# Taking one subtraction per head from VectorE's queue and putting it at the head of GpSimd's

## The chip, the cores and the metric

The kernel runs on one core of a Trainium2 chip. The metric is the device time of one execution in microseconds (us), and lower is better. The kernel before took 1219.11 us (median of 3 runs, 1217.5 to 1219.23).

## The reference

The input x has 128 batch rows, 64 heads (channels) and 1024 positions. For each head the reference masks x beyond a row's length and convolves it causally with a kernel that a diagonal state-space model (S4D, 64 modes) gives. It adds a skip term and masks again. The result, 1024 wide for each (row, head), then goes through a linear layer with 8 LoRA experts of rank 16, of which each row takes two:

```
P = dtA[:, :, None] * jnp.arange(length)
K = 2.0 * einsum('hn,hnl->hl', Cs, exp(P)).real          # one kernel of 1024 taps per head
y = (irfft(rfft(u_m, n=2L) * rfft(K, n=2L))[..., :L] + u_m * D[:, None]) * mask
base = y @ W_base.T + b_base                             # 1024 x 1024
rw, sel = top_k(y @ W_router.T, 2); rw = softmax(rw)     # 8 experts
out = x + base + einsum('ter,te,eor->to', einsum('td,erd->ter', y, A), w, B) * 2.0
```

## The kernel before, in words

The kernel walks through the 64 heads. A head's 1024 positions are 8 chunks of 128, and the 128 batch rows are the other axis of every tile. Inside a chunk the convolution is a product with a Toeplitz matrix (`toep`). From chunk to chunk it goes through a state of 128 numbers per batch row: `input_product` (L973) makes each chunk's input to the state in `ps_u`, `state_step` (L755) adds them up over 7 chunks on VectorE with ScalarE's `cross_terms` (L525), and `conv` (L981) adds the Toeplitz product and the states' product in `ps_y`. `linear` (L998) multiplies the masked result with the weights, `route` (L775) picks the experts, and `lora` adds their part.

Every float32 product is made of three faster ones: an operand is rounded to a high part (`_hi`, a copy on ScalarE) and the rest is a low part (`_lo`, a subtraction of the two). For the head's input that is `u_hi` (ScalarE, L505) and `u_lo` (VectorE, `split_u` L745, 128 x 1024 elements). The low parts of the states (`low_states` L289, two halves `s_lo`), of half of y (`low_y` L295) and of the table (`low_f` L301) are subtractions on GpSimd.

Each engine runs its own list of instructions in the order in which it is written, and semaphores are the only link between the lists. There is no scheduler. The heads are pipelined. In "head i" TensorE does the linear layer of head i, between its parts the convolution of head i + 1 and the input product of head i + 2. VectorE does the state steps 3 to 6 of head i + 1, then the low part of u for i + 2, `split_g` for i + 2, the routing of head i, the masking of head i + 1, and the state steps 1 and 2 of head i + 2. GpSimd does the second half of `s_lo` of head i + 1, `low_f` of i + 2, `low_y` of i + 1, a DMA that adds the bias, and the first half of `s_lo` of i + 2. SyncE issues the loads and stores; it loads x transposed of head i + 4 once `u_lo` of head i + 2 is there (L379).

Heads go in groups of four, by their place j = 0 to 3 in the group. The group's first head (j = 0) does more: VectorE puts the `angle_step`s of the next group between its state steps (L714 to L726, and L700), ScalarE then loads a table for the sines and one for the exponential, and GpSimd multiplies `decay` (L445) at the head's start and makes `powers` and `tables` (L254, L263: 11 instructions) at its end. This happens in 15 of the 16 groups: in the first, which is written out, and in the 14 turns of the loop.

Of the kernel before, what the change touches and what calls it, by code (L numbers as in the profile page):

```python
# [7 lines left out]
F32 = mybir.dt.float32  # L8
# [3 lines left out]
ALU = mybir.AluOpType  # L12
# [14 lines left out]
def s4d_lora_ffn(nc, x, xt, lengths, prm, skip, w_all, b_base, b2, out):  # L27
# [41 lines left out]
    with ExitStack() as ctx:  # L69
# [175 lines left out]
        def i_left(i, ahead):  # L245
            return not isinstance(i, int) or i + ahead < H
# [48 lines left out]
        def low_y(engine, i, j, half):  # L295
# [2 lines left out]
            engine.tensor_tensor(y_lo[:, j % 2, c, :], ym[:, c, :], y_hi[:, j % 2, c, :].bitcast(F32),  # L298
                                 ALU.subtract).then_inc(y_lo_ready[half], 1)

        def low_f(engine, i, j):  # L301
            engine.wait_ge(gf_hi_ready, 2 * i + 2)
            engine.tensor_tensor(f_lo[:, j % 2, :], tab[:, j % UNROLL, FCOL + 1:FCOL + NPOS],
                                 f_hi[:, j % 2, :].bitcast(F32), ALU.subtract).then_inc(f_lo_ready, 1)
# [101 lines left out]
        @block.gpsimd  # L406
        def _(pool):
            count = [0]

            def link(ins):  # L410
                count[0] += 1
                ins.then_inc(pool_chain, 1)
                pool.wait_ge(pool_chain, count[0])

            def iota(dst, pattern, base=0, channel=0):
                return pool.iota(dst, pattern, base=base, channel_multiplier=channel,
                                 allow_small_or_imprecise_dtypes=True)

            pool.memset(half_pi[:], math.pi / 2).then_inc(const_ready, 1)
            iota(pos[:], [[1, NPOS]]).then_inc(const_ready, 1)  # L420
            link(pool.memset(ident[:], 0.0))
            pool.affine_select(out=ident[:], in_=ident[:], compare_op=ALU.not_equal, fill=1.0, base=0,
                               pattern=[[-1, P]], channel_multiplier=1).then_inc(const_ready, 1)
            link(pool.memset(parity[:], 0.0))
            pool.memset(signs[:, 0, :], 1.0)
            pool.memset(signs[:, 1, :], -1.0)
            iota(rank_limit[:], [[1, E]], base=3 - E).then_inc(const_ready, 1)
            link(pool.memset(lower[:], 1.0))
            pool.affine_select(out=lower[:], in_=lower[:], compare_op=ALU.is_gt, fill=0.0, base=0,
                               pattern=[[1, E], [-1, E]], channel_multiplier=0).then_inc(const_ready, 1)  # L430
            iota(chunk_pos[:], [[P, NC]], channel=1).then_inc(const_ready, 1)
            pool.wait_ge(const_ready, 6)
            link(pool.memset(parity[0:N, 0:1], 1.0))
            pool.memset(parity[N:P, 1:2], 1.0).then_inc(const_ready, 1)
            pool.wait_ge(const_ready, 7)
            pool.memset(zeros, 0.0).then_inc(zeros_ready, 1)
            pool.wait_ge(zeros_ready, 1)

            def add_bias(j):

                pool.dma_start(x_slot(j), bias_rows[:], accum_op=ALU.add).then_inc(x_biased[j], 16)

            def decay_argument(g):
                pool.wait_ge(cur_ready, g + 1)
                pool.tensor_tensor(decay[:], over_pairs(0), pos[:].unsqueeze(1).broadcast_to([P, GP, NPOS]),  # L445
                                   ALU.mult).then_inc(decay_arg, 1)

            decay_argument(0)
            low_f(pool, 0, 0)
            low_states(pool, 0, 1)  # L450
            low_f(pool, 1, 1)
            pool.wait_ge(bias_in, 16)
            pool.wait_ge(x_loaded[0], 16)
            low_states(pool, 1, 0)
            add_bias(0)

            def head(i, j, t=None):
                if j == 0 and t is not None:
                    decay_argument(t + 1)
                if i_left(i, 1):  # L460
                    low_states(pool, i + 1, 1)
                if i_left(i, 2):
                    low_f(pool, i + 2, j + 2)
                if i_left(i, 1):
                    loads = 16 * (H // UNROLL) if t is None else 16 * t + 16 + 16 * ((j + 1) // UNROLL)
                    pool.wait_ge(x_loaded[(j + 1) % UNROLL], loads)
                    low_y(pool, i + 1, j + 1, 1)
                    add_bias((j + 1) % UNROLL)
                if i_left(i, 2):
                    low_states(pool, i + 2, 0)  # L470
                if j == 0 and t is not None:
                    powers(pool, t + 1)
                    tables(pool, t + 1)

            for j in range(UNROLL):
                head(j, j, 0)
            with pool.Fori(1, H // UNROLL - 1) as t:
                for j in range(UNROLL):
                    head(UNROLL * t + j, j, t)
            for i in range(H - UNROLL, H - 1):  # L480
                head(i, i % UNROLL)
# [172 lines left out]
        def _(dve):  # L654
# [87 lines left out]
                dve.tensor_tensor(w_lo[:, u, :], unit_words(u), w_hi[:, u, :].bitcast(F32),  # L742
                                  ALU.subtract).then_inc(w_lo_ready, 1)

            def split_u(i, j):  # L745
                dve.wait_ge(u_hi_ready, i + 1)
                dve.tensor_tensor(u_lo[:, j % 2, :, :], xt_slot[:, j % 2, :, :], u_hi[:, j % 2, :, :].bitcast(F32),  # L747
                                  ALU.subtract).then_inc(u_lo_ready, 1)

            def split_g(i):  # L750
                dve.wait_ge(gf_hi_ready, 2 * i + 1)
                dve.tensor_tensor(g_lo[:], ps_h[:, 0:P], g_hi[:].bitcast(F32), ALU.subtract).then_inc(g_lo_ready, 1)
# [82 lines left out]
            for n in range(EXP_STEPS):  # L835
                exp_step(n, a_nat, HP, s[0], s[1], s[7], 1 if n < 13 else 0)
                if n == 0:
                    ts(quot, angle, 1 / (2 * math.pi), MAGIC, ALU.mult, ALU.add, 1)
                elif n == 1:
                    ts(quot, quot, -MAGIC, None, ALU.add, ALU.bypass, 1)  # L840
                elif n < 5:
                    stt(angle, quot, -(TWO_PI_1, TWO_PI_2, TWO_PI_3)[n - 2], angle, ALU.mult, ALU.add, 1)
                elif n == 5:
                    ts(angle, angle, -PI_BELOW, PI_BELOW, ALU.max, ALU.min, 1)
                elif n == 6:
                    settle(1)
                    magnitude(quot, angle).then_inc(half_angle, 1)
                    dve.wait_ge(half_angle, 1)
                    split_u(0, 0)
                    powers(dve, 0)  # L850
                elif n == 7:
                    tt(inv, mag, mag, ALU.mult, 1)
                elif n == 8:
                    tt(em1, a_im, a_im, ALU.mult, 1)
                elif n == 9:
                    tt(inv, inv, em1, ALU.add, 0)
                elif n == 10:
                    settle(1)
                    link(dve.reciprocal(inv, inv))
# [47 lines left out]
            weight_low(0)  # L907
            weight_low(1)
            weight_low(2)
            split_u(1, 1)  # L910
            dve.wait_ge(masks_ready, NC)
            mask_y(0, 0)
            mask_y(0, 1)
# [8 lines left out]
            def head(i, j, t=None):  # L922
                g = None if t is None or j != 0 else t + 1
                if i_left(i, 1):
                    for c in range(3, NV):
                        state_step(i + 1, j + 1, c, g)
                if g is not None:
                    angle_step(g, 8)
                if isinstance(i, int) and i == 0:
                    dve.wait_ge(b2_hi_ready, 1)  # L930
                    dve.scalar_tensor_tensor(out=b2_lo[:], in0=b2_words[:], scalar=SCALING, in1=b2_hi[:].bitcast(F32),
                                             op0=ALU.mult, op1=ALU.subtract).then_inc(b2_lo_ready, 1)
                if i_left(i, 2):
                    split_u(i + 2, j + 2)
                    split_g(i + 2)
                route(i)
                if i_left(i, 1):
                    mask_y(i + 1, 0)
                    mask_y(i + 1, 1)
                    low_y(dve, i + 1, j + 1, 0)  # L940
                if j == 1 and t is not None:
                    dve.wait_ge(taps_hi_ready, t + 1)
                    dve.tensor_tensor(taps_lo[:], comb[:, 0, :, FCOL:FCOL + P], taps_hi[:].bitcast(F32),
                                      ALU.subtract).then_inc(taps_lo_ready, 1)
                split_hw(i)
                if i_left(i, 2):
                    state_step(i + 2, j + 2, 1)
                    if j == 1 and t is not None:
                        split_k(t + 1)
                    state_step(i + 2, j + 2, 2)  # L950
                sum_out(i, j, 0, t)
                sum_out(i, j, 1, t)
                sum_out(i, j, 2, t)
# [216 lines left out]
```

## Time and profile before

| | before |
|---|---|
| time, median of 3 runs | 1219.11 us |
| the profiled execution: its own time, its span | 1218.73 us, 1217.0 us |
| TensorE busy (mean granted clock) | 1188.2 us, 98% (0.989) |
| VectorE busy | 791.1 us, 65% |
| ScalarE busy | 646.5 us, 53% |
| GpSimd busy | 439.9 us, 36% |
| share of TensorE in the chain that ended last | 95% |

The span is the time from the first to the last instruction in one profiled execution. Busy time counts instructions of an engine that compute, each once. The granted clock is TensorE's clock as a share of its full 2.4 GHz. The chain is found by going back from the last instruction to whatever released it.

### The profile page before, as it was taken

The numbers are of one execution on the slowest core, as the hardware profiler recorded it, in microseconds if no ns is written. First come the engines' busy times: TensorE is split into PE (matmuls) and PEld (weight loads), VectorE is DVE, ScalarE is ACT, GpSimd is POOL, SyncE is SP. The second block draws the span as 40 slices with busy tenths as digits, with TensorE's granted clock in tenths as the row PEclk, the third lists the DMA queues.
The fourth block names the chain that finished last, engine by engine and source line by source line (L and its number), as shares of the span: only waits on it lengthen the run. The fifth ranks groups of instructions, "written<-read, shape, count | busy, mean of one in ns | idle before, by whom it ended". The sixth has DMA issues, their size and how long they took to land.

```text
span 1217.0 us, 22686 instructions
## 1 busy us (share of the span) xinstructions
PE 1188.2 (98%) x6568; PEld 1145.6 (94%) x6568; DVE 791.1 (65%) x2401; ACT 646.5 (53%) x1556; POOL 439.9 (36%) x517
## 2 busy tenths in 40 slices
PE   5799999999999999999999999999999999999998
PEld 4689999999999999999999999999999999999998
DVE  7866666666576666666666666666666666666563
ACT  5654655555464554655555464654655455464450
POOL 1252523524244342523425243342523425243221
PEclk8899999999999999999999999999999999999999
DMA  7444554644545544553644544553553644544521
GB/s 255 143 119 133 148 130 131 168 111 142 157 108 142 155 127 123 151 134 121 170 117 136 155 116 134 155 135 117 154 139 114 170 126 129 151 128 128 151 74 52
DMA packets 75077, 165.83 MB, mean 136 GB/s; under 512 B 7600, under 2 KB 41136, under 8 KB 75056
## 3 DMA queue, kind: packets, MB, share of 16 engines
q1 hardware_dynamic: 65840, 132.01, 33.3%
q0 software_dynamic: 9216, 33.56, 14.5%
q8 instruction: 10, 0.16, 0.1%
q14 instruction: 11, 0.09, 0.0%
HBM read 89.82 MB, written 42.17 MB: 108 GB/s over the span
## 4 chain that ended last, share of the span: by engine, by line
PE 95%; DVE 2%; ACT 1%; DMA 1%; issue 0%; SPq 0%; DVEq 0%
PE ps_base L1002 66%; PE ps_base L1014 7%; PE ps_y L988 7%; PE ps_u L978 6%; PE ps_y L995 6%; PE ps_base L1037 1%; DMA w_words<-in_w_all_dram 1%; PE ps_h L1009 1%; PE ps_h L970 1%; DVE w_lo L742 0%; DVE u_lo L747 0%; DVE state L768 0%; ACT ps_y L532 0%; ACT ps_y L531 0%; DVE small L671 0%
## 5 line engine op out<-in xcount | busy, mean ns | idle before, releaser
L1002 PE MATMUL ps_base<-w_hi,y_hi 128*128 128x384 f32 x1512 | 521.9, 345 | 0.0
L1002 PE MATMUL ps_base<-w_lo,y_hi 128*128 128x384 f32 x1512 | 512.1, 339 | 0.0
L1002 PE MATMUL ps_base<-w_hi,y_lo 128*128 128x384 f32 x1512 | 511.5, 338 | 0.0
L292 POOL TENSOR_TENSOR s_lo<-state,s_hi 128x512 fp32r<-128x512 f32 x127 | 163.6, 1288 | 378.2 <-ACT s_hi L537 378.2
L1002 PEld LDWEIGHTS ps_base<-w_hi,y_hi 128*128 128x128 f32 x1512 | 284.1, 188 | 4.6
L1002 PEld LDWEIGHTS ps_base<-w_lo,y_hi 128*128 128x128 f32 x1512 | 284.3, 188 | 0.0
L1002 PEld LDWEIGHTS ps_base<-w_hi,y_lo 128*128 128x128 f32 x1512 | 284.3, 188 | 0.0
L768 DVE TENSOR_TENSOR state<-state,ps_y 128x128 f32<-128x128 f32 x384 | 110.3, 287 | 148.2 <-ACT ps_y L532 146.3
L298 POOL TENSOR_TENSOR y_lo<-ym,y_hi 128x512 fp32r<-128x512 f32 x63 | 83.9, 1331 | 321.7 <-ACT y_hi L553 321.7
L531 ACT ACTIVATE ps_y<-state,tab 64x128 f32<-64x128 f32 x384 | 139.6, 364 | 104.3 <-DVE state L768 100.6
L553 ACT ACTIVATE y_hi<-ym 128x512 fp32r<-128x512 f32 x128 | 78.8, 633 | 147.3 <-DVE ym L773 147.3
L532 ACT ACTIVATE ps_y<-state,tab 64x128 f32<-64x128 f32 x384 | 142.3, 370 | 4.9
L760 DVE SCALAR_TENSOR_TENSOR state<-state,tab,ps_u 128x128 f32<-128x128 f32 x384 | 132.2, 344 | 10.1 <-ACT state L523 1.6
L814 DVE TENSOR_TENSOR slots<-ps_base,slots 128x388 f32<-128x388 f32 (+1 forms) x192 | 96.3, 510 | 56.5 <-PE ps_base L1014 55.8
L537 ACT ACTIVATE s_hi<-state 128x384 fp32r<-128x384 f32 (+1 forms) x128 | 74.2, 579 | 66.8 <-DVE state L768 66.8
L988 PE MATMUL ps_y<-u_hi,toep 128*128 128x512 f32 x256 | 101.7, 397 | 7.6 <-ACT s_hi L537 7.6
L625 ACT ACTIVATE weight<-below 128x8 f32<-128x8 f32 x64 | 13.1, 205 | 167.1 <-DVE below L787 167.1
L785 DVE COPY logit<-ps_base 128x8 f32<-128x8 f32 x64 | 10.6, 166 | 125.0 <-PE ps_base L1002 125.0
L747 DVE TENSOR_TENSOR u_lo<-xt_slot,u_hi 128x1024 fp32r<-128x1024 f32 x64 | 84.7, 1323 | 0.0
L773 DVE TENSOR_TENSOR ym<-ps_y,mask_cols 128x512 f32<-128x512 f32 x128 | 81.8, 681 | 0.0
L505 ACT ACTIVATE u_hi<-xt_slot 128x1024 fp32r<-128x1024 f32 x64 | 67.0, 1046 | 2.5 <-DMA xt_slot<-in_xt_dram 2.5
L1014 PE MATMUL ps_base<-b_hi,hwt_hi 128*128 128x388 f32 (+1 forms) x192 | 61.7, 321 | 2.6 <-DVE hwt_lo L805 2.6
(150 smaller groups left out, 1616.1 us busy)
## 6 DMA issues: line engine op xcount, KB each, us to landing
xt_slot<-in_xt_dram SPq DMA_DIRECT2D x64, 512.0 KB, 3.8
slots<-in_x_dram SPq DMA_DIRECT2D x64, 512.0 KB, 3.3
slots<-bias_rows POOLq DMA_DIRECT2D x64, 512.0 KB, 4.6
out_dram<-slots SPq DMA_DIRECT2D x63, 512.0 KB, 2.9
tab_dram<-comb SPq DMA_DIRECT2D x64, 129.5 KB, 2.4
toep<-k_dram SPq DMA_DIRECT2D x64, 128.0 KB, 3.3
tab<-tab_dram SPq DMA_DIRECT2D x63, 129.5 KB, 3.2
w_words<-in_w_all_dram SPq DMA_DIRECT2D x8, 580.0 KB, 9.5
```

Of the source, the lines that this page charges most:

```text
L292: engine.tensor_tensor(s_lo[:, a:b, :], state[:, a:b, :], s_hi[:, a:b, :].bitcast(F32), ALU.subtract).then_inc(s_lo_ready, 1)
L298: engine.tensor_tensor(y_lo[:, j % 2, c, :], ym[:, c, :], y_hi[:, j % 2, c, :].bitcast(F32), ALU.subtract).then_inc(y_lo_ready[half], 1)
L531: act.activation(cross[0:N, :], state[N:P, c - 1, :], ACT.Copy, scale=lam[N:P])
L532: act.activation(cross[N:P, :], state[0:N, c - 1, :], ACT.Copy, scale=lam[0:N]).then_inc(cross_ready, 1)
L747: dve.tensor_tensor(u_lo[:, j % 2, :, :], xt_slot[:, j % 2, :, :], u_hi[:, j % 2, :, :].bitcast(F32), ALU.subtract).then_inc(u_lo_ready, 1)
L760: dve.scalar_tensor_tensor(out=state[:, c, :], in0=state[:, c - 1, :], scalar=tab[:, j % UNROLL, LAM_RE:LAM_RE + 1], in1=v_chunk(c), op0=A ...
L768: dve.tensor_tensor(state[:, c, :], state[:, c, :], cross, ALU.add).then_inc(state_chain, 1)
L773: dve.tensor_tensor(ym[:, c, :], ps_y[half][:].rearrange(chunked, c=HALF), mask_cols[:, c, :], ALU.mult).then_inc(y_masked, 1)
L814: dve.tensor_tensor(x_slot(j)[:, a:b], ps_base[s][:, 0:b - a], x_slot(j)[:, a:b], ALU.add).then_inc(out_ready[s], 1)
L988: pe.matmul(ps_y[half][:], toep[:, j % UNROLL, part, :], u[:, j % 2, c, :], start=(n == 0), stop=False)
L1002: mm = pe.matmul(ps_base[s][:, 0:SEG[s + 1] - SEG[s]], y[:, j % 2, c, :], w[:, c, SEG[s]:SEG[s + 1]], start=(c == 0 and n == 0), stop=(c = ...
L1014: mm = pe.matmul(ps_base[s][:, 0:b - a], h[:], w[:, a:b], start=False, stop=(n == 2), skip_group_check=True)
```

## The change

The subtraction that makes `u_lo` for heads 2 to 63 moves from VectorE, where it stood behind the state steps, to GpSimd, where it stands in front of the second half of `s_lo`. A second wait, on the same semaphore that the instruction itself raises, stands before it. Heads 0 and 1 keep theirs on VectorE. The function is only renamed. Of the two pieces of `head` below the first is GpSimd's and the last VectorE's.

```diff
+        def low_u(engine, i, j):
+            engine.wait_ge(u_hi_ready, i + 1)
+            engine.tensor_tensor(u_lo[:, j % 2, :, :], xt_slot[:, j % 2, :, :], u_hi[:, j % 2, :, :].bitcast(F32),
+                                 ALU.subtract).then_inc(u_lo_ready, 1)
...
             def head(i, j, t=None):
                 if j == 0 and t is not None:
                     decay_argument(t + 1)
+                if i_left(i, 2):
+
+                    pool.wait_ge(u_lo_ready, i + 2)
+                    low_u(pool, i + 2, j + 2)
                 if i_left(i, 1):
                     low_states(pool, i + 1, 1)
...
-                    split_u(0, 0)
+                    low_u(dve, 0, 0)
...
-            split_u(1, 1)
+            low_u(dve, 1, 1)
...
                 if i_left(i, 2):
-                    split_u(i + 2, j + 2)
                     split_g(i + 2)
```

GpSimd in the loop, the start of a group's first head (`decay` is L445 before and L450 after). Before:

```order
L445 TENSOR_TENSOR decay<-cur,pos 128x258 [waits cur_ready]
L291 ISA
L292 TENSOR_TENSOR s_lo<-state,s_hi 128x512 [waits s_hi_ready]
L302 ISA
L303 TENSOR_TENSOR f_lo<-tab,f_hi 128x128 [waits gf_hi_ready]
```

After:

```order
L450 TENSOR_TENSOR decay<-cur,pos 128x258 [waits cur_ready]
L467 ISA
L302 REGISTER_ALU [waits u_lo_ready]
L303 TENSOR_TENSOR u_lo<-xt_slot,u_hi 128x1024 [waits u_hi_ready]
L291 ISA
L292 TENSOR_TENSOR s_lo<-state,s_hi 128x512 [waits s_hi_ready]
```

One subtraction of 128 x 1024 stands between `decay` and `s_lo`.

GpSimd in the loop, the end of that head and the start of the next (the last rows of `tables`, then the second head's work). Before:

```order
L281 TENSOR_TENSOR comb<-comb,signs 128x4 [waits tab_chain]
L270 REGISTER_ALU
L286 TENSOR_TENSOR comb<-comb,signs 128x2 [waits tab_chain]
L292 TENSOR_TENSOR s_lo<-state,s_hi 128x512 [waits s_hi_ready]
L302 ISA
L303 TENSOR_TENSOR f_lo<-tab,f_hi 128x128 [waits gf_hi_ready]
```

After:

```order
L281 TENSOR_TENSOR comb<-comb,signs 128x4 [waits tab_chain]
L270 REGISTER_ALU
L286 TENSOR_TENSOR comb<-comb,signs 128x2 [waits tab_chain]
L302 REGISTER_ALU [waits u_lo_ready]
L303 TENSOR_TENSOR u_lo<-xt_slot,u_hi 128x1024 [waits u_hi_ready]
L292 TENSOR_TENSOR s_lo<-state,s_hi 128x512 [waits s_hi_ready]
```

The same subtraction now stands between the tables and `s_lo`.

VectorE in the loop, the end of the first head's state steps. Before:

```order
L700 SCALAR_TENSOR_TENSOR turns<-theta 128x258
L746 REGISTER_ALU
L747 TENSOR_TENSOR u_lo<-xt_slot,u_hi 128x1024
L751 ISA
L752 TENSOR_TENSOR g_lo<-ps_h,g_hi 128x128
L785 COPY logit<-ps_base 128x8
```

After (`turns` is L709, `g_lo` L756 and `logit` L789 there):

```order
L709 SCALAR_TENSOR_TENSOR turns<-theta 128x258
L755 ISA
L756 TENSOR_TENSOR g_lo<-ps_h,g_hi 128x128
L789 COPY logit<-ps_base 128x8
```

The subtraction is gone, and `g_lo` and the routing follow the state steps directly.

## Rows read from the trace of the kernel before

**Rows 1.** Busy time by stretch: us of it, TensorE's busy us, granted clock, DMA

```profile
70.00:1210.00 1140.00, 1140.00 (x6357) 1.00 0.48 134
```

**Rows 2.** Waits of TensorE: whom for, us in total, times, longest

```profile
PE ps_base L1014 <- DVE hwt_lo L805: 2.6, 2, 2.0
```

**Rows 3.** Timeline, GpSimd and VectorE at a group's tables: start, us, instruction

```profile
585.59 0.75 POOL L280 TENSOR_TENSOR comb<-term_a,term_b 128x258 f32<-128x258 f32 x1
586.41 1.07 POOL L281 TENSOR_TENSOR comb<-comb,signs 128x4 f32<-128x4 f32 x1
585.78 1.63 DVE L747 TENSOR_TENSOR u_lo<-xt_slot,u_hi 128x1024 fp32r<-128x1024 f32 x1
...
76.05 0.20 POOL L281 TENSOR_TENSOR comb<-comb,signs 128x4 f32<-128x4 f32 x1
```

**Rows 4.** One line's instructions: ns min/median/max, first and last start

```profile
L747 DVE TENSOR_TENSOR u_lo<-xt_slot,u_hi x64: 1211/1219/2300, 12.4 to 1168.9; 128x1024 fp32r<-128x1024 f32 x64
```

**Rows 5.** Timeline, the program's start

```profile
7.39 0.78 POOL L445 TENSOR_TENSOR decay<-cur,pos 128x258 f32<-128x258 f32 x1 [3.91 <-DVE cur L708]
...
7.73 0.60 DVE L717 TENSOR_SCALAR turns<-theta 128x258 f32<-128x258 f32 x1
```

**Rows 6.** Timeline, a group's first head, up to the convolution

```profile
563.75 0.86 POOL L445 TENSOR_TENSOR decay<-cur,pos 128x258 f32<-128x258 f32 x1 [1.32 <-DVE cur L711]
564.69 0.29 DVE L717 TENSOR_SCALAR turns<-theta 128x258 f32<-128x258 f32 x1
568.17 0.63 ACT L537 ACTIVATE s_hi<-state 128x512 fp32r<-128x512 f32 x1 [0.50 <-DVE state L768]
571.08 0.39 PE L988 MATMUL ps_y<-u_hi,toep 128*128 128x512 f32 x1
```

**Rows 7.** Timeline, the same in the first group

```profile
57.65 0.63 ACT L537 ACTIVATE s_hi<-state 128x512 fp32r<-128x512 f32 x1 [0.50 <-DVE state L768]
58.42 0.47 PE L988 MATMUL ps_y<-u_hi,toep 128*128 128x512 f32 x1 [3.12 <-ACT s_hi L537]
```

**Rows 8.** Timeline, the first head from its routing on

```profile
571.28 0.17 DVE L785 COPY logit<-ps_base 128x8 f32<-128x8 f32 x1 [1.47 <-PE ps_base L1002]
572.45 0.19 ACT L625 ACTIVATE weight<-below 128x8 f32<-128x8 f32 x1
572.98 0.17 DVE L795 TENSOR_TENSOR gate<-gate,weight 128x8 f32<-128x8 f32 x1
573.84 1.28 DVE L773 TENSOR_TENSOR ym<-ps_y,mask_cols 128x512 f32<-128x512 f32 x2
578.21 0.28 PE L1014 MATMUL ps_base<-b_hi,hwt_hi 128*128 128x248 f32 x1
```

**Rows 9.** Timeline, the same stretch in the first group

```profile
63.97 1.28 DVE L773 TENSOR_TENSOR ym<-ps_y,mask_cols 128x512 f32<-128x512 f32 x2
65.98 0.27 ACT L523 ACTIVATE state<-ps_u 128x128 f32<-128x128 f32 x1
66.46 0.57 PE L1014 MATMUL ps_base<-b_hi,hwt_hi 128*128 128x248 f32 x1 [1.96 <-DVE hwt_lo L805]
```

**Rows 10.** Timeline, from the first head's tables to the next convolution

```profile
576.46 0.27 ACT L523 ACTIVATE state<-ps_u 128x128 f32<-128x128 f32 x1
579.58 1.01 POOL L292 TENSOR_TENSOR s_lo<-state,s_hi 128x384 fp32r<-128x384 f32 x1 [1.56 <-ACT s_hi L537]
587.71 1.29 POOL L292 TENSOR_TENSOR s_lo<-state,s_hi 128x512 fp32r<-128x512 f32 x1
589.71 0.23 DVE L787 TENSOR_SCALAR below<-logit,top 128x8 f32<-128x8 f32 x1
591.15 0.39 PE L995 MATMUL ps_y<-s_hi,f_hi 128*128 128x512 f32 x1
```

**Rows 11.** Granted clock by stretch: all engines, behind each wait of Rows 2

```profile
66.40:68.90 2.50, 2.44 (x9) 2.44 (x10) 1.50 (x7) 1.63 (x5) 1.75 (x2) 0.50 0.19 33
...
1211.00:1214.00 3.00, 2.74 (x15) 2.42 (x15) 1.18 (x3) 0.00 (x0) 0.00 (x0) 1.00 0.24 87
```

More of the change, by code:

```diff
@@ L743, in weight_low @@
                                   ALU.subtract).then_inc(w_lo_ready, 1)
[L745 to L748, printed above, removed]
             def split_g(i):
```

## The prediction

> **What bounds the kernel now.** I read the busy time by stretch first. From 70 to 1210 us TensorE is busy for 1140.00 of 1140.00 us, at the full granted clock [rows 1]. Whatever another engine saves there can't shorten the run. It can only become longer, by a wait that TensorE doesn't have now. The waits of TensorE come second: those for `hwt_lo` are 2.6 us in two waits [rows 2], one in the first head, the other in the last. A gain is possible there and in the start, nowhere else.
>
> So the question is which engine is just in time for TensorE. I read that from the timelines of GpSimd, VectorE and ScalarE beside TensorE's, in a group's first head and in the one behind it, because there the lists are fullest. The 14 turns of the loop repeat each other closely, so one group's rows stand for all.
>
> **What runs beside what.** The timeline at a group's tables shows a thing that decides this case. GpSimd's L280 ends at 585.59 + 0.75 = 586.34. VectorE's `u_lo` started at 585.78 and takes 1.63 us, where the same instruction has a median of 1.22 [rows 3, 4]. GpSimd's L281, 4 elements wide, starts at 586.41 and ends at 587.48, just behind the end of `u_lo` at 587.41; where no `u_lo` is beside it, it takes 0.20 us [rows 3]. The two engines don't slow each other, they take turns by whole instructions. It is so for a VectorE instruction with one input too: L717 at 7.73 takes 0.60 us beside `decay`, which ends at 8.17, and 0.29 us alone [rows 5, 6]. What VectorE reads from PSUM (L760, L768, L773) isn't stretched in those timelines.
>
> The Trainium skill, "SBUF — State Buffer", section "Who interferes with whom", says this as a rule: the pair of ports that VectorE and GpSimd share is locked for a whole instruction, and whoever starts first blocks the other. The trace agrees up to instructions of 1.3 us; none of 2.4 us stands in it. By the rule a long GpSimd instruction blocks for all of its length, which speaks against this change.
>
> **What is removed.** 62 subtractions of 1.22 us leave VectorE. In the loop VectorE waits behind them for TensorE's router product anyway, 1.47 us in the first head [rows 8], so this is worth nothing. GpSimd's L281 is no longer stretched: 1.07 - 0.20 = 0.87 us less at the tables [rows 3].
>
> **What is added.** 62 subtractions of 128 x 1024 on GpSimd. No row has that size. On GpSimd 384 elements take 1.01 us and 512 take 1.29 [rows 10], 0.28 us for each 128 more: 1.29 + 4 x 0.28 = 2.41. Twice the 512 would be 2.58. I take 2.4, with 2.6 as the upper end, and 1.3 as a lower end that I think remote (VectorE's own speed, no slower). The added wait on `u_lo_ready` is for GpSimd's own earlier subtraction, long done. SyncE's load of x transposed waits for a `u_lo` that is still ready a head earlier: nothing.
>
> In the second to fourth head of a group the subtraction has room: GpSimd waits there for ScalarE's `s_hi`, and VectorE's state steps read PSUM, so nobody is blocked. (The second head's comes behind the tables, below.)
>
> **The first head.** Here `decay` ends on GpSimd at 563.75 + 0.86 = 564.61 and `u_lo` follows at once, to about 567.0. VectorE's L717 wants to start at 564.69 [rows 6]. It is blocked until 566.97 and ends 0.16 behind that, as at 8.33 behind 8.17 [rows 5]: 567.13 instead of 564.98, 2.15 us late (2.33 with the 2.58). If L717 wins, L720 behind it is blocked as long. State steps and `angle_step`s alternate, so all that follows is late by as much. Then:
>
> - `s_hi` ends at 568.17 + 0.63 + 2.15 = 570.95. TensorE starts 0.14 us behind it (58.42 against 57.65 + 0.63) [rows 7]: 571.09. It got there at 571.08 [rows 6]. The slack is just used up.
> - ScalarE loads its tables behind `s_hi`, so `weight` starts at 574.60 instead of 572.45 and is there at 574.79. VectorE's L795 needs it: 574.85 instead of 572.98, 1.87 late. The masking `ym` moves from 573.84 to 575.71 [rows 8].
> - From `ym` to TensorE's first L1014 the first group shows what the chain takes when TensorE waits for it: 66.46 - 63.97 = 2.49 us [rows 9]. 575.71 + 2.49 = 578.20, and TensorE comes at 578.21 [rows 8]. Again nothing left, and no stall.
> - ScalarE's first state of the next head stands 65.98 - 63.97 = 2.01 us behind `ym` when it is this late [rows 9]: 577.72 instead of 576.46, 1.26 late.
>
> **The second head.** GpSimd's first half of `s_lo` and the tables behind it follow that state: 579.58 + 1.26 = 580.84. Until the tables were done it took 587.71 - 579.58 = 8.13 us [rows 10], now 0.87 less: 588.10. Then `u_lo`, to about 590.55 with 0.05 for its wait. VectorE's routing wants L787 at 589.71 [rows 10] and is blocked; it gets its turn of 0.10 us. Then the second half of `s_lo`, 1.29 us, to 591.94, and TensorE 0.14 behind: 592.08. It needs it at 591.15 [rows 10]. **The stall is 0.93 us, once in a group.** Without the turn of L787 it is 0.83; I take 0.9. Behind it VectorE's routing is blocked again, until 591.94, and I estimate it 2.2 us late; with the 0.9 that TensorE has lost by then I count the next `hwt_lo` as just in time. The two later heads pass nothing on, since their chains start from TensorE's own products.
>
> **The first group.** TensorE waits for `s_hi` there already, 3.12 us [rows 7], so the 2.15 are added in full. They come off again from the 1.96 us wait for `hwt_lo` [rows 9]: `ym` is late by 1.25, for the weight as above, and so is L1014. Net 1.25 us. The chain to the tables is then as late as TensorE itself, so only 2.4 - 0.87 = 1.5 us is added in front of `s_lo`, against a margin of 591.15 - 0.14 - (587.71 + 1.29) = 2.0 in the later groups [rows 10]. No second stall.
>
> **The sum.** 14 x 0.9 + 1.25 = 13.85 us. The profiled execution took 1218.73 us (span 1217.0), so it becomes about 1232.6. Beside the median of 1219.11 that is 0.4 lower, and the same sum on the median gives 1233.0. With 2.58 us for the subtraction the first head stalls 0.19, the tables come 0.18 later and the subtraction is 0.18 longer: 0.9 + 0.36 = 1.26 a group, 1.4 in the first, 1238. With only 0.6 a group it is 1229.
>
> **Rivals.**
>
> 1. *TensorE's clock falls at every stall.* After the wait of 1.96 us the granted clock is 0.50, that is 1.2 GHz, for 2.5 us; after the other one, 2.6 - 1.96 = 0.6 us at the end, it stays 1.00 [rows 2, 9, 11]. The new stall of 0.9 is nearer to the second. If it does fall, 2.5 us at half clock cost 1.25 more: 14 x 2.15 + 1.25 = 31, 1250 us. The Trainium skill, "TensorE: Matmul & The Clock Gate", section "A second HAM failure mode: psum-queue depth-cycling", tells of a kernel in which short idles between groups of matmuls made the clock go up and down; the wait of 0.6 us here doesn't show it.
> 2. *Part of the delay is absorbed.* If GpSimd gives way between `decay` and `u_lo`, or the late chain runs tighter than in the first group, the stall is 0.2 to 0.5 us: 1222 to 1228. For it: each of the links above ends within 0.1 us of its need, so small errors count. Against it: the second head's stall has three parts (the 1.26, the 2.4, the 0.87 off) that are each read directly.
> 3. *Not slower: VectorE isn't held up in the first head.* If L717 and what follows slip through beside `u_lo`, the tables end at 587.71 - 0.87 = 586.84, `u_lo` at 589.3, `s_lo` at 590.7, and 591.01 is early enough. No stall in the loop. In the first head the `u_lo` that stood before the routing (2.30 us there, the maximum [rows 4]) is gone, and most of the 1.96 us wait with it: 1217 to 1219. It decides at a delay of about 0.3 us in the first head. L717's 0.60 us speaks against it [rows 5].
>
> **Chances.** My forecast with its own range of 1228 to 1239: 0.62. Rival 1: 0.08. Rival 2: 0.17. Rival 3: 0.13, of which 0.07 lies within 0.2% (about what a measurement of this kernel can tell from no change, 2.4 us) and 0.06 below. So faster 0.06, same 0.07, slower 0.87. The range that should hold 8 in 10 leaves out most of rivals 1 and 3: 1222 to 1242.
>
> **What would show it.** In the profile after: GpSimd's `u_lo` at 2.4 us; in a group's first head L717 (or L720) at 2.4 us instead of 0.3; `s_hi` ending within 0.2 us of the start of L988; in the second head a wait of TensorE at L995 for `s_lo`, 14 times, 0.9 us each, 12 to 13 in total; L281 at 0.20 us; the wait for `s_hi` in the first group at 5.3 us. I am wrong if TensorE still has no wait from 70 to 1210 us, if its wait is at L988 or L1014 instead of L995, or if the granted clock falls behind the waits.

## The result, and the profile after

The changed kernel takes 1230.58 us (median of 5 runs, 1230.18 to 1231.79) against 1217.5 us for the kernel before in the same rounds. The ratio is 1.0107, with a 95% interval of 1.0093 to 1.0122: **slower by 13.1 us, or 1.1%**. The profiled execution's span went from 1217.0 to 1228.7 us, 11.7 us more.

The page of the changed kernel, busy time and then the chain that ended last:

```profile
span 1228.7 us, 22762 instructions
PE 1191.6 (97%) x6568; PEld 1140.4 (93%) x6568; DVE 775.5 (63%) x2339; ACT 641.6 (52%) x1556; POOL 558.2 (45%) x579
...
PE 61%; POOL 13%; DVE 10%; ACT 7%; issue 7%; DMA 1%; DVEq 0%; POOLq 0%; SPq 0%; ACTq 0%
```

The busy shares hardly tell what happened: TensorE is at 97% instead of 98%, and GpSimd, with 118 us more work, is still idle more than half of the time. (The 62 subtractions take 148.7 us there; GpSimd's other instructions got shorter, since VectorE's `u_lo` no longer runs beside them.) The chain tells it. Before, 95% of it was TensorE. Now it runs through GpSimd, VectorE and ScalarE for 30% of the span, so they set the end in part. The waits of TensorE (whom for; us in total, times, longest) name the place:

```profile
PE ps_y L991 <- ACT s_hi L546: 8.8, 2, 5.4
...
PE ps_y L998 <- POOL s_lo L292: 6.3, 15, 0.5
...
PE ps_base L1017 <- DVE hwt_lo L809: 1.5, 2, 0.8
```

The middle row is new: 15 waits for GpSimd's `s_lo`, one in each group that makes tables. Between 70 and 1210 us there was none before [rows 1]. The last row is what [rows 2] were.

The timeline of the changed kernel in the group that the prediction walked through follows. By then it runs 5.00 us later than before (its L991 at 576.07 stands against L988 at 571.08 [rows 6], and the engines around it are 4.99 to 5.00 us late), so that much is to be taken off for a comparison.

```profile
569.56 2.39 POOL L303 TENSOR_TENSOR u_lo<-xt_slot,u_hi 128x1024 fp32r<-128x1024 f32 x1
569.69 2.41 DVE L726 TENSOR_SCALAR turns<-theta 128x258 f32<-128x258 f32 x1
575.29 0.63 ACT L546 ACTIVATE s_hi<-state 128x512 fp32r<-128x512 f32 x1 [0.50 <-DVE state L772]
576.07 0.41 PE L991 MATMUL ps_y<-u_hi,toep 128*128 128x512 f32 x1
579.87 0.17 DVE L799 TENSOR_TENSOR gate<-gate,weight 128x8 f32<-128x8 f32 x1 [1.30 <-ACT weight L634]
580.73 1.28 DVE L777 TENSOR_TENSOR ym<-ps_y,mask_cols 128x512 f32<-128x512 f32 x2
583.21 0.38 PE L1017 MATMUL ps_base<-b_hi,hwt_hi 128*128 128x248 f32 x1
585.85 1.01 POOL L292 TENSOR_TENSOR s_lo<-state,s_hi 128x384 fp32r<-128x384 f32 x1 [0.93 <-ACT s_hi L546]
592.68 0.21 POOL L281 TENSOR_TENSOR comb<-comb,signs 128x4 f32<-128x4 f32 x1
593.12 2.40 POOL L303 TENSOR_TENSOR u_lo<-xt_slot,u_hi 128x1024 fp32r<-128x1024 f32 x1
594.83 0.71 DVE L791 TENSOR_SCALAR below<-logit,top 128x8 f32<-128x8 f32 x1
595.47 1.34 POOL L292 TENSOR_TENSOR s_lo<-state,s_hi 128x512 fp32r<-128x512 f32 x1
596.87 0.50 PE L998 MATMUL ps_y<-s_hi,f_hi 128*128 128x512 f32 x1 [0.43 <-POOL s_lo L292]
```

The first two rows are the cause's first half. VectorE's `turns` (L717 in [rows 6], 0.29 us) starts 0.13 us behind GpSimd's `u_lo` and lasts as long as that does, 2.41 us. The next rows carry the delay on: `s_hi`, then `weight`, then `ym`, each against its row in [rows 6, 8]. The last four are the second half: behind the tables comes another 2.40 us of `u_lo`, then `s_lo`, and then TensorE's L998, which [rows 10] had at 591.15 and which comes at 596.87 - 5.00 = 591.87.

### The profile page after: what moved, and what is told of

Its sections match the earlier page's. It is cut to its first block, busy times and chain, and to the rows that moved or that the text cites. A ratio compares the mean times of both kernels' runs of the same rounds, so it can differ in the third digit from the quotient of the medians.

```text
span 1228.7 us, 22762 instructions
## 1 busy us (share of the span) xinstructions
PE 1191.6 (97%) x6568; PEld 1140.4 (93%) x6568; DVE 775.5 (63%) x2339; ACT 641.6 (52%) x1556; POOL 558.2 (45%) x579
## 4 chain that ended last, share of the span: by engine, by line
PE 61%; POOL 13%; DVE 10%; ACT 7%; issue 7%; DMA 1%; DVEq 0%; POOLq 0%; SPq 0%; ACTq 0%
PE ps_base L1005 40%; PE ps_base L1017 6%; PE ps_u L981 5%; PE ps_y L998 4%; PE ps_y L991 4%; ACT L500 3%; DVE turns L726 3%; POOL u_lo L303 3%; POOL s_lo L292 2%; DVE ym L777 2%; DVE state L772 2%; DVE theta L732 1%; POOL slots L446 1%; POOL comb L280 1%; POOL comb L276 1%
## 5 line engine op out<-in xcount | busy, mean ns | idle before, releaser
L292 POOL TENSOR_TENSOR s_lo<-state,s_hi 128x512 fp32r<-128x512 f32 x127 | 148.2, 1167 | 275.3 <-ACT s_hi L546 275.3
L303 POOL TENSOR_TENSOR u_lo<-xt_slot,u_hi 128x1024 fp32r<-128x1024 f32 x62 | 148.7, 2399 | 0.0
L789 DVE COPY logit<-ps_base 128x8 f32<-128x8 f32 x64 | 10.6, 166 | 163.1 <-PE ps_base L1005 163.1
L991 PE MATMUL ps_y<-u_hi,toep 128*128 128x512 f32 x256 | 101.7, 397 | 8.8 <-ACT s_hi L546 8.8
L634 ACT ACTIVATE weight<-below 128x8 f32<-128x8 f32 x64 | 13.1, 205 | 167.0 <-DVE below L791 167.0
L1017 PE MATMUL ps_base<-b_hi,hwt_hi 128*128 128x388 f32 (+1 forms) x192 | 62.8, 327 | 1.5 <-DVE hwt_lo L809 1.5
```

Of the source, the lines that this page charges most:

```text
L292: engine.tensor_tensor(s_lo[:, a:b, :], state[:, a:b, :], s_hi[:, a:b, :].bitcast(F32), ALU.subtract).then_inc(s_lo_ready, 1)
L303: engine.tensor_tensor(u_lo[:, j % 2, :, :], xt_slot[:, j % 2, :, :], u_hi[:, j % 2, :, :].bitcast(F32), ALU.subtract).then_inc(u_lo_ready, 1)
L991: pe.matmul(ps_y[half][:], toep[:, j % UNROLL, part, :], u[:, j % 2, c, :], start=(n == 0), stop=False)
L1017: mm = pe.matmul(ps_base[s][:, 0:b - a], h[:], w[:, a:b], start=False, stop=(n == 2), skip_group_check=True)
```

## The experiments

All of them start from the changed kernel and move or add work on GpSimd's list. Where both engines make some of the `u_lo`, VectorE waits for the last `u_lo` in the same way as GpSimd does.

**Which of the two halves costs.** The first kernel gives the first head of each of the 15 groups back to VectorE, the second gives back the second head.

```diff
-                if i_left(i, 2):
+                if i_left(i, 2) and (not (j == 0 and t is not None)):      # second kernel: j == 1
                     pool.wait_ge(u_lo_ready, i + 2)
                     low_u(pool, i + 2, j + 2)
...
+                    if (j == 0 and t is not None):                         # second kernel: j == 1
+                        dve.wait_ge(u_lo_ready, i + 2)
+                        low_u(dve, i + 2, j + 2)
                     split_g(i + 2)
```

> Only the first head of each group of four (in 15 groups) has its low part of u on VectorE again; all other heads keep it on GpSimd. Theory (the wait of 0.7 us is the sum of two things, the 2.1 us by which VectorE is held up in the first head and the 2.4 us in front of the low states in the second): without the first of them the tables end about 1.3 us earlier, the low states are ready at about 590.7 on the clock of the kernel before against a need of 591.1, and TensorE has no wait in the loop: 1217 to 1219 us. Rival (GpSimd's list behind the tables is too long by itself): 14 waits of about 0.7 us remain, 1227 to 1229 us.

Measured: 1217.16 us, ratio to the kernel before 1.0005 (0.9996 to 1.0015). In its timeline the `s_lo` of the second head is done at 586.88 + 1.29 = 588.17, and TensorE takes it at 588.82 without a wait:

```profile
584.53 2.40 POOL L303 TENSOR_TENSOR u_lo<-xt_slot,u_hi 128x1024 fp32r<-128x1024 f32 x1
586.88 1.29 POOL L292 TENSOR_TENSOR s_lo<-state,s_hi 128x512 fp32r<-128x512 f32 x1
...
588.82 0.39 PE L1000 MATMUL ps_y<-s_hi,f_hi 128*128 128x512 f32 x1
```

So in the loop the 2.4 us in front of `s_lo` are not too much by themselves: 0.6 us are left. The rival falls. One wait for `s_lo`, of 0.2 us, is left in the first group; TensorE loses 0.50 us there (why, see the first group below), and nothing in the loop.

> Only the second head of each group has its low part of u on VectorE again; the first head keeps it on GpSimd. Theory: VectorE is still 2.1 us late in the first head and the tables end 1.3 us late, but the low states follow at once, ready at about 590.3 against 591.1: no wait at L998, only the 0.1 us per group at the first L1017, 1218 to 1220 us. Rival (the delay of VectorE in the first head is by itself what costs): 1224 us or more, with waits at L991 or L1017.

Measured: 1219.74 us, 1.0026 (1.0015 to 1.0036). VectorE is held up as in the changed kernel, but no wait for `s_lo` is left. The TensorE waits of this kernel for `s_hi` and `hwt_lo`:

```profile
PE ps_y L993 <- ACT s_hi L545: 9.6, 2, 5.3
...
PE ps_base L1019 <- DVE hwt_lo L808: 1.9, 2, 1.2
```

All four of those waits are outside the loop. The time is 3 us over the kernel before, inside the 1218 to 1220 that were expected, but more than 0.1 us a group. In the loop TensorE loses 0.13 us a group at L1019, 1.8 us in all, though the page shows no wait there; the rest is in the first group (see below). So this delay isn't free, but it is a small part of the 13 us. **Neither half makes the loss; both together pass the slack of 2.0 us.**

**Another order.** The same work on GpSimd, with the low states first.

```diff
+                if i_left(i, 1):
+                    low_states(pool, i + 1, 1)
                 if i_left(i, 2):
                     pool.wait_ge(u_lo_ready, i + 2)
                     low_u(pool, i + 2, j + 2)
-                if i_left(i, 1):
-                    low_states(pool, i + 1, 1)
```

> All heads from the third on keep their low part of u on GpSimd, but behind the second half of the low states instead of in front of it. Theory: in the first head decay is no longer followed by a 2.4 us instruction, so VectorE's angle steps are not held up, and in the second head the low states no longer wait for 2.4 us; only the routing is blocked for about 1 us, which has room: 1217.5 to 1221 us. Rival (2.4 us more on GpSimd in every head cost wherever they stand): 1226 us or more.

Measured: 1217.94 us, 1.0012 (1.0003 to 1.0022). All 62 subtractions are on GpSimd here, and 12 of the 13 us are gone. What costs is where the instruction stands, not that GpSimd has it. The remaining 1 us isn't lost in the loop: TensorE runs 1.72 us ahead of the trace of the kernel before at 80 us and still 1.66 us ahead at 1210 us. The only new wait of TensorE is one of 0.6 us for `hw` in the first group. Some 0.5 us stand in the first group (see below); the other half stays open.

**What a further delay costs at either place.** The subtraction is done twice, first in the second head, then (another kernel) in the first head of each group.

```diff
                     pool.wait_ge(u_lo_ready, i + 2)
+                    if j == 1 and t is not None:                           # the other kernel: j == 0
+                        pool.wait_ge(u_hi_ready, i + 3)
+                        pool.tensor_tensor(u_lo[:, j % 2, :, :], xt_slot[:, j % 2, :, :],
+                                           u_hi[:, j % 2, :, :].bitcast(F32), ALU.subtract).then_inc(u_again, 1)
+                        pool.wait_ge(u_again, t + 1)
                     low_u(pool, i + 2, j + 2)
```

> As the changed kernel, but in the second head of each group the same subtraction is done twice on GpSimd. Theory (what stands in front of the low states there adds one for one): each of 14 waits grows from 0.7 to 3.1 us, the first group's by as much, 15 x 2.4 = 36 us more than the changed kernel, 1266 us, if TensorE's clock stays at its full level behind such a wait. If it falls to half for some 2.5 us behind each, 1.25 us more a group: 1285 us. Rival (other chains hide part of it): below 1255 us.

Measured: 1278.53 us (ratio 1.0509). The waits for `s_lo` became 2.8 us each, which is 2.4 more, as expected. But 1278.5 us is between the two times that were expected, 12 us above the first. The waits, and the stretches behind three of them (us, TensorE's busy us, granted clock, DMA share, GB/s), show why:

```profile
PE ps_y L1004 <- POOL s_lo L293: 41.9, 15, 2.8
```

```profile
159.30:164.00 4.70, 4.70 (x17) 0.64 0.25 58
236.90:241.60 4.70, 4.68 (x25) 1.00 0.24 56
313.00:317.70 4.70, 4.70 (x17) 0.64 0.21 56
```

After waits of the same length TensorE is at a mean of 0.64 behind one and at 1.00 behind the next, in turn. The distance from one wait to the next alternates with it, 77.6 and 76.05 us, with one exception (77.6 twice in a row, from 927.6 to 1082.8 us). So each fall costs 1.6 us, and it comes in about every second group: 8 of them make the 12 us. The rival of a hidden part falls: what is added in front of this `s_lo` adds one for one, and the clock comes on top.

> As the changed kernel, but in the first head of each group the same subtraction is done twice on GpSimd, so VectorE is held up by 4.5 us instead of 2.1. Theory (the changed kernel has just used up the room of 2.2 us at L991, so every further 0.1 us there is lost): a wait for s_hi at L991 of 2.2 to 2.5 us appears in each of 14 groups and the first group's grows by as much, the wait at L998 keeps its 0.4 us; 15 x 2.4 = 36 us more than the changed kernel, 1266 us, and up to 1285 us where the clock falls behind such waits as it did in every second group when the second head's was doubled. Rival (there is more room at L991 than read): below 1255 us.

Measured: 1264.69 us (1.0387), 34.1 us more than the changed kernel. The wait appears at the place that was expected:

```profile
PE ps_y L997 <- ACT s_hi L552: 38.2, 16, 7.4
...
PE ps_y L1004 <- POOL s_lo L293: 4.8, 11, 0.5
```

Of the 16 waits two belong to the start. The other 14 are 1.9 us each. The start of the matmul moved by 2.06 us against the changed kernel and the next one by 2.15, out of 2.4 added, so there were 0.2 to 0.3 us of room at L991. The clock fell behind 4 of the 14 (0.64 behind the waits at 136.9 and 365.2 us, 1.00 behind those at 213.5 and 289.3). Where it fell, TensorE came later to L1004 and had no wait there, which is why that row counts 11 and not 15. So the first head has next to no room left either, and the rival falls.

**The first group by itself.** Only head 2's subtraction is on GpSimd.

```diff
-                if i_left(i, 2):
+                if i_left(i, 2) and (isinstance(i, int) and i == 0):
                     pool.wait_ge(u_lo_ready, i + 2)
                     low_u(pool, i + 2, j + 2)
```

> The low part of u is on GpSimd for head 2 alone (in head 0 of the first group); all others are back on VectorE. This isolates the term of the first group, which the prediction put at 1.25 us and the trace of the changed kernel puts near nothing. Theory: the wait for s_hi grows by about 2 us, the wait for hwt_lo shrinks from 1.96 to about 0.8 us, and behind it the granted clock stays at 1.00 where it is 0.50 for 2.5 us in the kernel before, which gives 1.2 us back: within 0.5 us of the kernel before, 1216.3 to 1217.3 us. Rival (the 1.25 us are real and another difference of the two runs hid them): 1218 us or more, with the clock at half behind the wait.

Measured: 1217.6 us, 1.0004 (0.9995 to 1.0013), between the two ranges that were expected. The time alone can't tell 0 from 1.25 us, as the interval is 1 us to either side. The wait for `s_hi` grew by 2.2 us and the one for `hwt_lo` shrank, and the stretch behind the latter, the same 2.5 us as in [rows 11], is at full clock here, where the kernel before had 0.50.

```profile
66.40:68.90 2.50, 1.94 (x12) 1.00 0.02 7
```

That fits the theory, but it doesn't show that the shorter wait is the reason. The kernel with the other order has a wait for `hwt_lo` as long as that of the kernel before, 1.96 us, and the clock behind it is full too:

```profile
66.12 0.38 PE L1016 MATMUL ps_base<-b_hi,hwt_hi 128*128 128x248 f32 x1 [1.96 <-DVE hwt_lo L808]
```

```profile
66.10:68.60 2.50, 2.48 (x15) 1.00 0.14 26
```

And the kernel with the memset (below), whose first group does the same work as that of the kernel before, waits for `hwt_lo` for only 1.06 us, since its clock fell in another place before it, and goes on at full clock:

```profile
65.50 0.38 PE L1022 MATMUL ps_base<-b_hi,hwt_hi 128*128 128x248 f32 x1 [1.06 <-DVE hwt_lo L811]
```

So the clock in the first group can differ where the work is the same. From the L1037 at 45.70 us to the L1014 at 70.23 us the kernel before takes 24.53 us with the fall behind its wait. The same stretch takes 23.17 us in the kernel with the memset and in the one that gave the first heads back, which both have head 2's subtraction on VectorE and a full clock behind the wait. It takes 24.51 us here, 24.49 in the kernel that gave the second heads back and 24.52 in the changed kernel, which all have it on GpSimd in front of `s_lo`. (In the other order it takes 23.68.) So at the same clock behind the wait the move of head 2's subtraction costs 1.35 us, as far as one trace of each kernel can tell.

**What kind of GpSimd instruction blocks.** All subtractions are back on VectorE. GpSimd writes 128 x 512 zeros behind `decay`, to a tile that is written again later.

```diff
                 if j == 0 and t is not None:
+                    if not isinstance(t, int):
+                        pool.wait_ge(out_ready[1], i)
                     decay_argument(t + 1)
...
+                if j == 0 and t is not None and not isinstance(t, int):
+                    pool.memset(y_lo[:, (j + 1) % 2, HALF:NC, :].bitcast(F32), 0.0).then_inc(y_cleared, 1)
+                    pool.wait_ge(y_cleared, t)
```

> All low parts of u on VectorE as in the kernel before; in the first head of the 14 groups of the loop GpSimd does a memset of 128 x 512 behind decay instead (a tile that is overwritten later in the head, so the output is the same). Question: does a GpSimd instruction that only writes hold up VectorE's L726 (turns from theta, one input)? If the block comes with any GpSimd instruction, L726 takes as long as the memset lasts from its start, some 0.6 us instead of 0.29; if it takes a GpSimd instruction that reads, 0.29. The time: 1217 to 1219 us either way.

Measured: 1216.51 us in one run. The timeline (`turns` is at L728 in this kernel; the expectation called it L726):

```profile
562.22 0.52 POOL L469 MEMSET y_lo<- 128x512 f32 x1
562.37 0.52 DVE L728 TENSOR_SCALAR turns<-theta 128x258 f32<-128x258 f32 x1
```

`turns` takes 0.52 us instead of 0.29 and ends 0.15 us behind the memset's end, as in the other 13 turns of the loop (0.42 to 0.58 us, 0.15 behind each). An instruction that reads nothing blocks this one too.

No kernel here is shown to beat the kernel before: the ratios 1.0004 and 1.0005 are no difference, and the one run of 1216.51 us lies within the runs of the kernel before (1215.5 to 1219.0).

## Why the prediction came out as it did

The forecast was 1233.0 us or 13.85 us more. It measured 13.1 us more on the medians and 11.7 us more in the spans of the two profiles. Step by step, with 5.00 us taken off the times after:

- *TensorE is the bound and can only lose.* Yes. The subtractions that left VectorE gave nothing in the loop: VectorE's waits for the router product only grew, from 125.0 to 163.1 us in all.
- *VectorE is held up by the whole 2.4 us.* Yes: `u_lo` takes 2.39 to 2.40, L726 2.41. Undoing it in the first head removed the loss.
- *The chain of the first head.* `s_hi` ended at 570.92 (570.95 said), `ym` started at 575.73 (575.71), L1017 at 578.21 (578.20), the first half of `s_lo` at 580.85 (580.84), `u_lo` at 588.12 (588.10 and 0.05 for its wait, which isn't there). That "nothing is left" at L991 held: nothing that stays was lost there. At L1017 it was right to about 0.1 us, but not to nothing: within its first pieces TensorE's delay against the kernel before grew by 0.13 us in each group.
- *The stall at L998, 0.9 us.* This term was too large. TensorE's L998 came 0.59 us late and the matmul behind it another 0.11, 0.70 in all. The turn of L791 cost `s_lo` 0.05 (1.34 instead of 1.29) where 0.10 were set, and TensorE started 596.87 - 596.81 = 0.06 behind `s_lo`, where I had taken the 0.14 that stands behind `s_hi` [rows 7]. With the 0.13 lost before it a group costs 0.83, and 14 x 0.83 = 11.6 us instead of 12.6. The view of the waits has 6.3 us in 15 waits, where I had said 12 to 13 in 14: it puts only 0.43 to each, since the end of the matmul before it is modelled; how far a start moves against the kernel before is the better measure.
- *The first group, 1.25 us and no second stall.* The first half held, the second failed. At 45.7 us, before GpSimd's first `u_lo` at 53.3, TensorE was already 0.53 us ahead of the other trace, which has nothing to do with the change. From there the wait for `s_hi` grew by 2.2 us, the one for `hwt_lo` shrank by 1.2, as said, and L1017 came 0.82 + 0.53 = 1.35 late. Then the traces part: behind its `hwt_lo` wait the kernel before ran at half clock, the changed kernel at full clock:

```profile
67.20:69.70 2.50, 2.42 (x15) 1.00 0.16 33
```

  Over the next 2.5 us that gave 0.82 + 0.54 = 1.36 us back (L1017's third piece stood at 69.69 instead of 70.23). The experiments don't tie this to the change: the clock was full there in every other kernel, also behind a wait of 1.96 us and in the two whose head 2 has its subtraction on VectorE. The second stall did come. The forecast let the tables be as late as TensorE. They were 0.84 us late (the half of `s_lo` in front of them started at 70.07 instead of 69.23), while TensorE, at full clock, was 0.54 early. So the margin wasn't the 2.0 us of the later groups: in the kernel with the memset, at full clock too, it is 78.90 - 0.14 - (76.43 + 1.30) = 1.0 us, and the 1.5 us that the forecast reckoned with don't fit in it. TensorE lost 0.50 us:

```profile
79.69 1.35 POOL L292 TENSOR_TENSOR s_lo<-state,s_hi 128x512 fp32r<-128x512 f32 x1
...
81.09 0.50 PE L998 MATMUL ps_y<-s_hi,f_hi 128*128 128x512 f32 x1 [0.24 <-POOL s_lo L292]
```

- *The sum.* In the two profiles the first group comes to -0.53 + 1.35 - 1.36 + 0.50 = -0.04 us. With the 11.6 of the loop and 0.1 at the end that is the 11.7 of the spans. Without the clock's share and the head start it is 1.85 us, and 11.6 + 1.85 + 0.1 = 13.6, within the interval of the medians' 13.1 (11.3 to 14.9 us). The forecast's 13.85 is as near as it is partly by luck: its groups were 1.0 us too dear and its first group 0.6 too cheap.
- *Rival 1, the clock falls at each stall.* It didn't, at waits of 0.2 to 0.8 us. The doubled kernels show that the danger was real: at 2.8 us it falls in about every second group.
- *Rivals 2 and 3.* The first-head block was complete, so neither came. But a loss near nothing wasn't far. By my estimate another 0.7 us off the tables would have left no stall at L998 and 0.13 us a group at L1017; the 0.87 us that L281 gave back (0.21 us, as said) show how much such a small thing decides.

The Trainium skill, "SBUF — State Buffer", section "Who interferes with whom", has the lock last for a whole instruction. That was shown only for 1.3 us before; the 2.41 us of L726 and the 0.52 us behind a memset agree with it. The runs add that a waiting engine gets its turn between two GpSimd instructions in a row: L791 ran between `u_lo` and `s_lo`.

## What to carry to other kernels

An engine that is idle half of the time isn't free: ask what stands right behind the moved instruction in its list, and which short instructions of VectorE it will block for its whole length. Put the long GpSimd instruction behind the one that TensorE waits for and away from VectorE's small SBUF work; with the same 62 subtractions one place cost 13 us and the next one 1. Two delays that each fit into the slack cost 0.13 us and nothing a group alone and 0.83 us together, so slack has to be added up along the chain and not judged for each edit. What TensorE's clock does behind a wait can differ between two kernels that do the same there: before a difference of clock is put down to a change, look at the same place in a few more traces.

## What the runs showed of the hardware

- A wait of TensorE costs more than its idle time. The first matmul behind one is followed 0.10 us later than usual (L998: the delay is 5.72 us at its start and 5.82 at the next one).
- Waits of equal length didn't do the same to the clock. At 2.8 us the mean of the next 4.7 us was 0.64 and 1.00, mostly in turn; at 1.9 us the clock fell behind 4 of 14; at 1.96 us in the first group it was 0.50 for 2.5 us in one kernel and 1.00 in another; at 0.4 us it was 1.00.
- A GpSimd memset, which reads nothing, held up a VectorE instruction with one SBUF input until 0.15 us behind its end.
